# A four-layer graph network: where the first stage transposes its inner layer and makes its halves

**Trace summary.** One profiled execution on the slowest core, in us unless ns is written; L12 is line 12 of the kernel. 1 busy time (PEld: TensorE's weight loads), 2 busy tenths in 40 slices (PEclk: granted clock), 3 DMA queues, 4 the chain that ended last, 5 costly groups with the idle time before them and its releaser, 6 DMA issues.

```text
span 3117.4 us, 53520 instructions
## 1 busy us (share of the span) xinstructions
PE 2533.1 (81%) x19142; PEld 2039.4 (65%) x19142; DVE 1941.7 (62%) x3852; ACT 1035.4 (33%) x1659; POOL 976.0 (31%) x1006
## 2 busy tenths in 40 slices
PE   7776777777776999999999996577777878787787
PEld 6665666666665888888877774555555555555554
DVE  8896777777776223232344444677777777777775
ACT  0004555555555000000011112444444444445444
POOL 1480000000000000000000003777777777777750
PEclk9998888888888999999999997799999999999998
DMA  3134444444444888888766663466666666666654
GB/s 79 10 26 174 179 178 176 181 177 177 182 178 161 302 304 296 294 299 302 293 238 236 240 245 122 134 189 205 199 198 209 198 203 203 195 206 198 207 173 132
DMA packets 215062, 615.69 MB, mean 197 GB/s; under 512 B 56444, under 2 KB 147286, under 8 KB 183600
## 3 DMA queue, kind: packets, MB, share of 16 engines
q1 hardware_dynamic: 161424, 432.82, 40.4%
q0 software_dynamic: 46480, 123.70, 12.8%
q10 hardware_dynamic: 7056, 57.81, 5.2%
HBM read 525.69 MB, written 89.38 MB: 197 GB/s over the span
## 4 chain that ended last, share of the span: by engine, by line
PE 55%; DVE 15%; ACT 14%; issue 8%; DMA 3%; POOL 3%; ACTq 2%; DVEq 1%; POOLq 0%; SPq 0%
PE acc L1648 21%; PE acc L1604 8%; PE pair L1682 6%; ACT r_l L802 6%; DVE sc L1214 4%; PE pair L1622 4%; PE pair L1699 3%; PE psA L1542 3%; ACT r_l L804 3%; POOL r_rows L672 2%; DVE r_rows L1212 2%; ACT r_zq L748 2%; DVE r_rows L1104 1%; PE pair L1718 1%; PE psA L1671 1%
## 5 line engine op out<-in xcount | busy, mean ns | idle before, releaser
L672 POOL DMA_INDIRECT r_rows<-kv_tab,idx_cur x882 | 835.4, 947 | 273.9 <-issue 272.6
L1648 PE MATMUL acc<-r_zq,r_rows 128*128 128x256 f16 x7203 | 819.7, 273 | 6.4 <-DVE r_zq L1040 6.4
L1648 PEld LDWEIGHTS acc<-r_zq,r_rows 128*128 128x128 bf16 x7203 | 710.7, 99 | 103.9 <-issue 10.8
L658 POOL DMA_DIRECT2D kv_tab<-store x49 | 26.5, 541 | 1643.3 <-DVE store L1162 1585.9
L748 ACT CAST r_zq<-pair 128x784 bf16<-128x784 f32 x392 | 303.8, 813 | 266.7 <-PE pair L1622 262.1
L1622 PE MATMUL pair<-r_rows 128*128 128x196 bf16 x1568 | 211.9, 273 | 197.9 <-DVE r_rows L1104 149.3
L1682 PE MATMUL pair<-r_zq,r_l 128*128 128x128 f32 x1764 | 239.7, 291 | 158.9 <-DVE r_rows L1212 87.9
L1699 PE MATMUL pair<-r_oh,r_w 128*128 128x512 bf16 (+1 forms) x1716 | 363.6, 367 | 0.0
L1682 PEld LDWEIGHTS pair<-r_zq,r_l 128*128 128x128 f32 x1764 | 216.9, 198 | 192.3 <-DVE r_rows L1212 107.9
L1622 PEld LDWEIGHTS pair<-r_rows 128*128 128x128 bf16 x1568 | 148.0, 106 | 237.8 <-DVE r_rows L1104 148.0
L1756 PE MATMUL acc<-r_rows,r_oh 128*128 128x136 f32 x1764 | 227.0, 290 | 87.0 <-DVE r_rows L1226 87.0
(11 more groups left out here) (222 smaller groups left out, 3154.0 us busy)
## 6 DMA issues: line engine op xcount, KB each, us to landing
r_rows<-adj SPq DMA_DIRECT2D x147, 1568.0 KB, 6.9
adj<-r_zq SPq DMA_DIRECT2D x49, 1568.0 KB, 5.1
r_oh<-adj SPq DMA_DIRECT2D x132, 512.0 KB, 4.2
r_rows<-in_edge_attr ACTq DMA_DIRECT2D x49, 1152.0 KB, 5.1
r_tab<-drow_tab SPq DMA_DIRECT2D x49, 576.0 KB, 4.2
r_rows<-kv_tab,idx_cur POOLq DMA_INDIRECT x882, 2.8
r_rows<-adj SPq DMA_DIRECT2D x12, 640.0 KB, 4.4
kv_tab<-store POOLq DMA_DIRECT2D x49, 128.0 KB, 6.2
```

The lines of the kernel that those rows point to most:

```text
L672: pool.indirect_dma_start(rows[:, w.mod(2), k * D2:(k + 1) * D2], None, kv_tab, bass.IndirectOffsetOnAxis(ap=idx_cur[:, w.mod(2), k:k + 1] ...
L1648: m = mm(acc[:, G.mod(2), 0:width], aslot[:, G.mod(3), s, :], z[:, s, :], start=(s == 0), stop=(s == NW - 1))
```

**Old kernel.**

| What | Value |
| --- | --- |
| Time, median of 3 | 3121.08 us (3119.09 to 3122.93) |
| Profiled execution | 3119.17 us |
| Its span | 3117.4 us |
| 300 to 500 us: VectorE busy | 147.38 us |
| 300 to 500 us: TensorE busy | 148.86 us |
| 300 to 500 us: ScalarE busy | 116.55 us |
| 300 to 500 us: granted clock, DMA share | 0.87, 0.46 |

**Reference program.**

```python
def _L0_gnn_ref(x, edge_index, edge_attr, W1, b1, gamma, beta, prelu_a, W2, b2):
    n = x.shape[0]                                   # 6250 nodes, 106250 edges, 128 features
    col = edge_index[1]
    summed = jax.ops.segment_sum(edge_attr, col, num_segments=n)
    cnt = jax.ops.segment_sum(jnp.ones((edge_attr.shape[0],), edge_attr.dtype), col, num_segments=n)
    agg = summed / jnp.maximum(cnt, 1.0)[:, None]
    h = jnp.concatenate([x, agg], axis=1)
    h = h @ W1 + b1                                  # the inner layer, 256 wide
    mu = jnp.mean(h, axis=-1, keepdims=True)
    var = jnp.mean(jnp.square(h - mu), axis=-1, keepdims=True)
    h = (h - mu) * jax.lax.rsqrt(var + 1e-05) * gamma + beta
    h = jnp.where(h >= 0, h, prelu_a[0] * h)
    return h @ W2 + b2
...
x = _layernorm(x + _L0_gnn_ref(x, edge_index, edge_attr_128, ...), axis=-1)
```

**Patch.** The transposes of the inner layer of window `e` are issued behind block 23 of window `w` and no longer behind block 31. ScalarE makes the halves in round 6 of the same pass, ahead of the copies of the last 8 blocks, and no longer at the start of the next pass. The root for the inner layer is taken in round 4, right behind the other one. On TensorE the transpose of the next `x` now stands behind the last edge features, with a wait for the halves ahead of it.

```diff
+            def hidden_halves(e):
+                act.wait_ge(s_tp, e.v * 3 + 3)
+                act.wait_ge(s_hT, e.v + 1)
+                for a in range(2):
+                    h = psB[:, a * P:(a + 1) * P]
+                    nc.scalar.activation(hp[:, a, :], h, ACT.Relu, bias=beta[:, a:a + 1], scale=gamma[:, a:a + 1]).then_inc(s_half, 1)
+                    nc.scalar.activation(hn[:, a, :], h, ACT.Identity, bias=beta_n[:, a:a + 1], scale=gamma_n[:, a:a + 1]).then_inc(s_half, 1)
+
             def l0(w, e, f, summed=True):
-                if f is not None:
-
-                    act.wait_ge(s_tp, f.v * 3 + 3 if e is None else e.v * 3 + 1)
-                    act.wait_ge(s_hT, f.v + 1)
-                    for a in range(2):
-                        h = psB[:, a * P:(a + 1) * P]
-                        nc.scalar.activation(hp[:, a, :], h, ACT.Relu, bias=beta[:, a:a + 1], scale=gamma[:, a:a + 1]).then_inc(s_half, 1)
-                        nc.scalar.activation(hn[:, a, :], h, ACT.Identity, bias=beta_n[:, a:a + 1], scale=gamma_n[:, a:a + 1]).then_inc(s_half, 1)
...
                     if f is not None and q == 4:
                         std_of(f.v * 2 + 2)
-                    if e is not None and q == 5:
+                    if e is not None and q == 4:
                         hidden_std(e.v * 2 + 1)
+                    if e is not None and q == 6:
+                        hidden_halves(e)
...
                     if f is not None and b == QB:
                         l0_out(f)
+                    if e is not None and b == 3 * QB:
+                        l0_turn(e, None)
...
-                l0_turn(e, w)
                 if w is None:
                     return
                 l0_features(w, KM, K)
+                if e is not None:
+                    pe.wait_ge(s_half, e.v * 4 + 4)
+                l0_turn(None, w)
```

**Forecast.** The prediction took VectorE to set the first stage's pace; with its waits removed and another chain ending last, the window falls 2.8 us to 12.6 us, over 46 windows 129 us, giving 2992 us, range 2945 to 3045 us.

**After the run.** Faster: a run takes 4.3% less time than it did.

The changed kernel took 2985.52 us in the median, against 3120.62 us for the kernel before: a ratio of 0.9566, with a 95% interval of 0.9554 to 0.9578. The profiled execution's span fell from 3117.4 to 2983.7 us, by 133.7 us, and all of that lies in the first stage. The root of the inner layer (L738 in both kernels) is taken 49 times, first at 258.1 and last at 1009.6 us before, first at 256.4 and last at 874.1 us after: one window fell from 15.66 to 12.87 us (the distance divided by 48).

The account below looks back on a forecast made before the run.

Parts of the forecast that it names:

- its shortest window: Low end of the predicted first-stage window: 12.0 us, in a range of 12.0 to 13.4 us, likeliest 12.6 us.
- VectorE as the one that sets the pace: First stage: VectorE sets the pace; its two waits take 3.89 us of a 15.42 us window, 11.5 us without them.
- a second chain through TensorE and ScalarE: First stage: another chain then ends last, so the window is 12.0 to 13.4 us and not 11.5 us.
- third leg: From the reciprocal to the next last one-hot table, 4.75 us: loses the wait for the root, about 1.6 us.
- its second: Leg from the first product of the inner layer (L1628) to the reciprocal, 5.96 us: loses at most 0.4 us.
- the first leg: Last one-hot table to product L1628, 4.71 us: loses 0.4 us of transposes, up to 1.2 us more by the clock.
- the clock as an extra: First leg: up to 1.2 us more comes off if TensorE, idle for less long, keeps the high clock.
- The way to a slower kernel: Halves ahead of ScalarE's last two count copies hold TensorE's buffers; windows lose 0.5 us: 3144 us; chance of slower 0.03.

**Why the prediction was right, and where it missed.**

The prediction was 2992 us, by way of a window (one round of the first stage) that falls by 2.8 us to 12.6 us. Measured were 2985.52 us and a window that falls by 2.79 us, from 15.66 to 12.87 us in the mean of the stage. One slip of its sum changes nothing: with all of its terms taken off, its shortest window is 11.8 and not 12.0 us.

**The main cause.** In the first stage VectorE hardly paused but at two waits for ScalarE in each window: 2.28 us for the halves of the inner layer (its scaled and shifted values, made once through ReLU and once times the slope) and 1.62 us for the inner layer's root, 102.4 and 72.8 us over 45 windows. The change makes both earlier on ScalarE and removed both waits (5.0 us and nothing are left). With VectorE's late return at the root gone, the tables that TensorE waits for come sooner, and TensorE's clock stays high. Each part was measured by itself, as a share of the time before:

| Kernel | Time | Ratio | Clock in the stage |
| --- | --- | --- | --- |
| before, TensorE's idle time filled with 12 unused products | 3096.68 us | 0.9938 | 1.00 |
| before, the inner layer's root one round earlier | 3027.66 us | 0.9701 | 1.00 |
| early transposes and halves, root as before | 3100.82 us | 0.9935 | 0.91 and 0.89 |
| the same, with 6 unused products in TensorE's idle time | 3059.74 us | 0.9818 | 1.00 |
| the whole change | 2985.52 us | 0.9566 | 1.00 |

The clock column is for 300 to 500 us, and in the third row for 500 to 700 us as well. Against the kernel at the high clock (0.9938), the earlier root gives 2.4% and the early halves 1.2%; with the clock's own 0.6% that sums to 4.2%, where the whole change gives 4.3%, a difference inside the intervals of about 0.16 points on each ratio. So the main cause is the earlier root, about 74 us; the early halves give about 37 us, and the clock about 19 us.

**Wrong: VectorE as the one that sets the pace.** The prediction began with this and counted both of VectorE's waits into the window. In the kernel before, the chain of work that ended last lies mostly on TensorE (from 300 to 850 us the edge sums are 32.6% of it and the counts 15.4%, VectorE's one-hot tables 6.0%). It comes back to VectorE at the wait for the root, and the wait for the halves is not on it: what VectorE gains there, it waits longer at the root. The early halves show this with the clock held up and the root late. They cut the time from the end of a window's last one-hot table to the first product of the inner layer from 4.09 to 3.32 us, 0.30 us of it because the transposes no longer stand ahead of the edge sums, 0.47 us because ScalarE's copies for that product no longer stand behind the halves. From the product to the next last table it stayed at 11.06 and 11.02 us, and VectorE's wait for the root rose from 1.4 to 1.9 us. Over 48 windows the 0.77 us are the 37 us measured. With the root moved alone the chain does run through VectorE and its 2.1 us wait for the halves, in a window of 13.63 us.

**Right: most of the chain that remains.** The prediction said that not all of the 3.9 us of waits would be gained, because a second chain through TensorE and ScalarE would then end last. It does: in the changed kernel no piece of the chain from 366 to 380 us is on VectorE. The prediction took its third leg (from the reciprocal of the outer deviation to the last table) to lose 1.6 us, its second (from the first product to that reciprocal) at most 0.4 us. In one window they lost 1.63 and 0.10 us. What VectorE waits for now agrees: 0.39 us for the outer root, which stands behind three count copies, and 0.35 us for the second product.

**Wrong in its parts: the first leg.** From the last table to the first product of the inner layer the prediction took 0.4 to 1.6 us off: 0.4 us for the transposes that stood ahead of the edge sums, and up to 1.2 us if the clock stayed high. In one window the leg lost 0.94 us, inside that, but the sums are no longer what the product waits for. They end 1.67 us sooner after the last table, 1.34 us of it by the clock (the 14 sums went from 3.09 to 1.75 us; in the mean of the stage before they took 2.75 us). From the end of the sums to the first product it was 0.52 us before (382.10 to 382.62) and is 1.25 us after (372.99 to 374.24), 0.73 us given back in each window, and the prediction had no term for it. The transpose of the next `x`, now behind the sums, and the third copy on ScalarE that goes with it make the smaller part: with the same order, the root late and the clock held up, the stretch is 0.80 us, and ScalarE waits 0.52 us for that transpose. In the changed kernel ScalarE does not wait for it. The transpose ends at 373.09 us, and ScalarE comes to the copies at 373.52 us, because it is busy without a pause from 369.14 us on with count copies, the halves and the last two count copies. So some 0.45 us of the 0.73 us come from the order on ScalarE, and that the leg still came out inside what was predicted is in part luck.

**Too weak: the clock as an extra.** The prediction named the high clock as a possible addition. It is that for the kernel before, where filling the idle time gave 0.6%. For the early halves it is a condition: without the earlier root they gained 0.65%, and with the clock held up by unused products 1.8%, of which 0.6% is the clock's own. The move of the root shortens TensorE's idle time from 3.1 to 1.6 us, and with that move alone the clock was 1.00 from 300 to 700 us; so the earlier root is also what lets the early halves pay. The Trainium skill, in "TensorE: Matmul & The Clock Gate", section "What's actually happening", says that the low clock is the default and that activity lifts it; the trace agrees, with 0.50 behind an idle time of 3.1 us and 1.00 throughout where unused products filled it.

**The way to a slower kernel did not open, but part of its cost is there.** It was that the halves, now ahead of the last two count copies on ScalarE, hold up TensorE's buffers. TensorE's wait for count copies rose from 0.92 to 1.29 us a window (40.6 us over 44 to 56.8 us over 44), but that wait stands ahead of block 12, behind the first count copies of the window and the issue of the edge load, and not at the copies behind the halves; with the root moved alone it is 1.28 us too. In one window of the changed kernel the halves end at 372.07 us, when TensorE is still at its edge sums. What the halves and those two count copies push back are the copies for the first product, by the 0.45 us above.

**What to carry to other kernels.**

Where one engine works through a fixed order, list every place at which it stops for another, and ask of each whether the value could have been made in the idle time of the one who makes it: here a root moved by one round, with no work added or removed, gave 3.0%, of which 0.6% is the clock. Do not add the waits up: of two in a row, only the one that the last chain runs through is worth its length. Then follow the chain that is next in line and count what the new order puts into it, on the engine that makes the value early most of all. And before an early start on TensorE is judged by itself, look at the granted clock of the stretch that follows its idle time: the same edit was worth 0.65% or, with the clock held up, 1.8%.

**What was not expected of the hardware.**

The clock did not need one long idle stretch to fall. With the early halves alone TensorE waited 1.55 us, made two transposes, and waited 1.14 us, and in seven of ten windows in a row its edge sums then ran slow, at a granted clock of 0.50 and 0.62 in two of them; in the other three, with the same waits, it stayed at 1.00 and the sums took 1.75 us. With the root moved alone, where TensorE waits 1.65 us ahead of its sums and its next wait, of 0.92 us, comes only behind them, it stayed at 1.00 from 300 to 700 us. An f32 product of 128 by 128 shows as two instructions: 24 of them are 48 in the trace and took 5.54 us at the 2.4 GHz level.
